# Attention pipeline of a recommender kernel: look-ahead of three stages shortened by one unit, field-pair copies moved to even slots, loop body of seven iterations

**Profiler page.** One profiled execution on the slowest core, in us unless ns is written; L12 is line 12 of the kernel. 1 busy time (PEld: TensorE's weight loads), 2 busy tenths in 40 slices (PEclk: granted clock), 3 DMA queues, 4 the chain that ended last, 5 costly groups with the idle time before them and its releaser, 6 DMA issues.

```text
span 7823.4 us, 418599 instructions
## 1 busy us (share of the span) xinstructions
PE 6801.1 (87%) x178304; PEld 4799.9 (61%) x178304; DVE 5420.2 (69%) x9929; ACT 4048.8 (52%) x7361; POOL 3828.0 (49%) x3976
## 2 busy tenths in 40 slices
PE   5888888888888888888888888888888889888887
PEld 3666666666666666666666666666666666666665
DVE  4766667677676676666676767766767677677776
ACT  3555455555555555555555555555554555555554
POOL 6454544545545445454454454544545545445450
PEclk9999999999999999999999999999999999999999
DMA  4555555555555555555555555555555555555554
GB/s 110 120 132 119 130 129 121 131 124 126 130 120 134 127 122 131 122 126 129 119 135 124 126 129 122 130 128 122 133 125 124 134 121 132 129 119 133 126 125 99
DMA packets 747582, 981.29 MB, mean 125 GB/s; under 512 B 179497, under 2 KB 594486, under 8 KB 746038
## 3 DMA queue, kind: packets, MB, share of 16 engines
q1 hardware_dynamic: 637494, 846.74, 44.3%
q0 software_dynamic: 108544, 109.34, 6.9%
HBM read 116.47 MB, written 0.07 MB: 15 GB/s over the span
## 4 chain that ended last, share of the span: by engine, by line
PE 34%; SPq 16%; issue 13%; POOL 10%; DMA 9%; ACT 8%; DVE 8%; ACTq 0%; POOLq 0%; another core or an unknown queue 0%; DVEq 0%
SPq L227 9%; PE s_ps L495 8%; POOL rows L318 8%; PE o_ps L481 7%; PE qk_ps L371 6%; DMA k_bd<-qk_sb 5%; SPq L239 4%; ACT qk_sb L516 4%; PE v_ps L389 4%; PE td_ps L438 3%; DMA pt_bd<-pt_sb 3%; DVE row_max L600 3%; DVE e_sb L602 3%; SPq L253 3%; PE o_ps L403 3%
## 5 line engine op out<-in xcount | busy, mean ns | idle before, releaser
L318 POOL DMA_INDIRECT rows<-in_table,idx_now x3328 | 3210.4, 965 | 1203.5 <-issue 1014.7
L600 DVE TENSOR_REDUCE row_max<-s_ps 128x16 f32<-128x416 f32 x1536 | 906.6, 590 | 2019.5 <-PE s_ps L495 1966.1
L509 ACT ACTIVATE e_sb<-e_sb 128x416 f32<-128x416 f32 x1536 | 845.3, 550 | 2379.9 <-DVE e_sb L602 2184.3
L371 PE MATMUL qk_ps<-x,w_k 64*64 64x416 f32 x6144 | 1444.0, 543 | 505.2 <-ACT x L566 320.6
L495 PE MATMUL s_ps<-k_bd,qk_sb 128*32 128x104 f32 x49152 | 1447.0, 257 | 236.6 <-DMA k_bd<-qk_sb 226.1
L481 PE MATMUL o_ps<-pt_bd,v_sb 128*32 128x104 f32 x49152 | 1462.9, 260 | 103.3 <-DMA pt_bd<-pt_sb 79.7
L389 PEld LDWEIGHTS v_ps<-w_v,x 64*64 64x64 f32 x49152 | 1112.9, 139 | 684.1 <-issue 676.3
L374 PE MATMUL qk_ps<-x,w_q 64*64 64x416 f32 x6144 | 1444.6, 547 | 0.0
L481 PEld LDWEIGHTS o_ps<-pt_bd,v_sb 128*32 128x32 f32 x49152 | 1106.1, 111 | 551.4 <-issue 438.5
L495 PEld LDWEIGHTS s_ps<-k_bd,qk_sb 128*32 128x32 f32 x49152 | 1184.6, 111 | 321.5 <-DMA k_bd<-qk_sb 298.1
L566 ACT ACTIVATE x<-o_ps 128x416 f32<-128x416 f32 x1536 | 802.5, 522 | 970.5 <-PE o_ps L481 846.2
(11 more groups left out here) (43 smaller groups left out, 3637.5 us busy)
## 6 DMA issues: line engine op xcount, KB each, us to landing
pt_bd<-pt_sb SPq DMA_DIRECT2D x3072, 128.0 KB
k_bd<-qk_sb SPq DMA_DIRECT2D x3072, 104.0 KB
x_dnn<-by_field SPq DMA_DIRECT2D x512, 128.0 KB
rows<-in_table,idx_now POOLq DMA_INDIRECT x3328
x_dnn<-by_field SPq DMA_DIRECT2D x256, 160.0 KB
x_all<-in_xt SPq DMA_DIRECT2D x64, 39.0 KB
idx_in<-in_idx SPq DMA_DIRECT2D x65, 26.0 KB, 2.9
w_emb<-in_w SPq DMA_DIRECT2D x2, 832.0 KB
```

Of the source, the lines that this page charges most:

```text
L318: pool.indirect_dma_start(out=rows[:, f, half], out_offset=None, in_=table, in_offset=bass.IndirectOffsetOnAxis(ap=idx_now[:, 2 * f + e:2 ...
L371: pe.matmul(qk_ps[halves[1 - e], 1, 0:COLS], w_k[half, l, :], src[half, c, :, 0:FIELDS], start=True, stop=True)
L600: dve.tensor_reduce(row_max[:, :], scores, AX, ALU.max).then_inc(max_done, 1)
```

**Old kernel.**

- time, median of 3: 7835.35 us (7834.94 to 7858.44)
- profiled execution, own time: 7825.11 us
- span in its profile: 7823.4 us
- mean granted TensorE clock: 0.965
- TensorE matmul busy: 6801.1 us (87%)
- VectorE busy: 5420.2 us (69%)
- ScalarE busy: 4048.8 us (52%)
- GpSimd busy: 3828.0 us (49%)
- SyncE's DMA queue, share of the 16 DMA engines: 44.3%
- slots (64 iterations of 24 units), pairs of slots: 1536, 768

**Reference program.**

```python
def _interacting_layer(att, wq, wk, wv, wres):
    q = _split_heads(jnp.einsum('bfe,eo->bfo', att, wq))
    k = _split_heads(jnp.einsum('bfe,eo->bfo', att, wk))
    v = _split_heads(jnp.einsum('bfe,eo->bfo', att, wv))
    scores = jnp.einsum('hbik,hbjk->hbij', q, k)
    attn = jax.nn.softmax(scores, axis=-1)
    out = jnp.einsum('hbij,hbjd->hbid', attn, v)
    ...
    out = out + jnp.einsum('bfe,eo->bfo', att, wres)
    return jax.nn.relu(out)
logit = jax.nn.relu(X @ lin_W + lin_b)
emb = emb_tables[jnp.arange(N_SPARSE), sparse_idx]
att = emb
for l in range(L):
    att = _interacting_layer(att, Wq[l], Wk[l], Wv[l], Wres[l])
...
h = jax.nn.relu(dnn_in @ dnn_W1 + dnn_b1)
h = jax.nn.relu(h @ dnn_W2 + dnn_b2)
stack = jnp.concatenate([att_flat, h], axis=-1)
return jax.nn.sigmoid(logit + stack @ out_W)
```

**Modification.** Queries and keys run six units ahead in place of seven, scores four in place of five, probabilities three in place of four. Both DMA groups of SyncE, keys and probabilities, depend on the parity of the unit and so move from even to odd slots; the twins' copies move from odd to even slots. The body of the loop holds seven iterations in place of one, and each engine's loop is made by its own `Fori`, without the back-edge hint.

```diff
-PROJ, SCORE, PROB, VALUE = 7, 5, 4, 1
+PROJ, SCORE, PROB, VALUE = 6, 4, 3, 1
...
-TWIN_SLOTS = ((13, 13, 13, 13), (15, 15, 15, 15), (17, 17, 19, 19))
+TWIN_SLOTS = ((12, 12, 12, 12), (14, 14, 14, 14), (18, 18, 20, 20))
...
+UNROLL = 7
...
         def over_slots(eng, slot):
             for s in range(FIRST, TURN):
                 slot(0, s)
-
-            with nc.Fori(0, ITERATIONS - 1, engines=bass.OrderedEngineSet([eng.engine]), hint_back_edge=True) as it:
-                for s in range(TURN, TURN + UNITS):
+            with eng.Fori(0, ITERATIONS - UNROLL, UNROLL) as it:
+                for s in range(TURN, TURN + UNROLL * UNITS):
                     slot(it, s)
             for s in range(TURN, TURN + UNITS):
                 slot(ITERATIONS - 1, s)
```

**After the run.** Run time went up by 34.1%.

| | before | after |
|---|---|---|
| time, median | 7846.9 us (7834.94 to 7879.97, 4 runs) | 10530.62 us (10511.27 to 10543.02, 4 runs) |
| ratio | | 1.3409, 95% interval 1.3359 to 1.3459 |
| span in the profile | 7823.4 us | 10526.1 us |
| one pair of slots (span / 768) | 10.19 us | 13.71 us |
| granted TensorE clock, mean | 0.965 | 0.861 |

A forecast was written before the change was run, and what follows sets the result against it. A loop through several engines, not TensorE, was taken as the bound; through both DMA groups 13.9 us times 768 gave 10,700 us, 10,200 with sooner landings; with 800 for the clock and 170 off for turns, 10,450 us was stated, range 9,900 to 11,300.

The forecast's parts named there:

- a loop that closes once in two slots: Scores, VectorE, ScalarE, SyncE's key DMAs, their landing, next scores: claimed to bound the kernel before, 10.2 us a pair.
- the loop through the probabilities: After the change, scores to scores through both DMA groups: 13.6 us quiet, 14.7 us beside twins, 13.9 us on average.
- the third, the landing: From first probability issue to their landing: 6.2 us, up to 0.7 us sooner at a lower DMA load.
- the second term: On SyncE, from key issue to probability issue: 2.8 us in a quiet stretch, 3.9 us beside twins' copies.
- the forecast's mix of the two: Quiet and twin values of the key-to-probability issue time, with four pairs of twelve taken as beside twins.
- the turns: Turns of the loop body: the longer body takes away 54 of 63, about 3 us each, saving 170 us.
- the clock's term: TensorE's lower clock after idling: if in each pair, output and scores about 1 us longer, 800 us in all.

**Why the prediction was right, and which of its terms were off.**

**The main cause.** A pair here is two neighbouring slots, in which SyncE sends one group of four DMAs with keys and one with probabilities. With the new distances the probabilities are sent in one odd slot and needed by the output matmuls in the next slot, in place of the one after it, and they go out in the same slot as the keys, behind them. TensorE waits for them in 765 of 768 pairs of slots, 2671.1 us in all against 79.7 us before, and as the scores stand behind the output matmuls in its order, everything that follows is late by that. The new distances and twins' slots alone, in the old loop, gave 10,461 us; the longer body alone gave 7,720 us against 7,835 us of the kernel before. The measured time of the change is 10,530.6 us, the forecast was 10,450 us, in a range of 9,900 to 11,300 us.

**Which loop bounds the kernel: right for the kernel after, overstated for the kernel before.** The prediction took as the bound not TensorE, busy 87%, but a loop that closes once in two slots, through scores, VectorE, ScalarE, SyncE and a landing. After the change TensorE is busy 72%, and the chain of waits goes through the probabilities' landing (19%) and both issues of SyncE (20% and 15%) over the whole span, with no landing of keys in it. In the kernel before this loop, closed by the keys' landing, ruled some pairs and not all. TensorE's matmuls waited for keys 235 times in 768 pairs, and TensorE's own work had the largest share of the chain:

```profile
PE s_ps L495 <- DMA k_bd<-qk_sb: 226.1, 235, 4.0
```

```profile
PE 34%; SPq 16%; issue 13%; POOL 10%; DMA 9%; ACT 8%; DVE 8%; ACTq 0%; POOLq 0%; another core or an unknown queue 0%; DVEq 0%
```

The forecast did not rest on that sentence, as its sum was made of the loop through the probabilities alone.

**How the loss divides.** Two things had to come together. With only the probabilities' distance shortened, and the two groups of DMAs in different slots, the kernel took 8,529 us (1.098 of the kernel before, against 0.985 with the old distance): a single slot alone costs some 11% of the old time. The other 24%, up to 1.341, come with the two groups in one slot and with what that brings; in the kernel with separate slots the keys were also freed from waiting for ScalarE's exponential, and queries, keys and scores kept their old distances, and the part of these in the 24% was not separated. With the probabilities ahead of the keys the kernel still took 10,214 us, and with the probabilities sent by ScalarE 10,128 us (these three kernels were each measured once). The order of the two and the issuing queue are thus a small part; by what is left, that both have to be sent and land within the slot is the large one. From the first issue of the first to the landing of the second it was 8.0 us in the mean with the keys first, 8.1 us with the probabilities first, and 7.4 us with two queues, where the DMA engines were 80 to 86% busy in the middle of it.

**The terms of a pair.** The means are taken over the pairs in which TensorE waited for probabilities, 725 of them, the first and last twenty of the run left out.

| from, to | forecast | one pair | mean |
|---|---|---|---|
| end of scores, first issue of keys | 2.8 us | 2.75 us | 2.8 us |
| first issue of keys, first of probabilities | 2.8 us, beside twins 3.9 us | 3.87 us | 3.2 us |
| first issue of probabilities, landing | 6.2 us, at a lower load 5.5 us | 4.27 us | 4.8 us |
| landing, end of scores | 1.8 us, and about 1 us for the clock | 3.17 us | 2.8 us |
| sum | | 14.06 us | 13.6 us |

Three terms came out, and the third, the landing, was some 0.7 us too long: 540 us in 768 pairs. The reason for the two values of the second term is not borne out. The pair with 3.87 us has none of the twins' copies (those of the gathered fields, on the same queue) near it (none between 5128 and 5236 us in SyncE's timeline); one of the eight issues is often long, with twins and without. That the forecast's mix of the two, 3.2 us, is the measured mean is luck.

**The stated time: closer than its sum.** The terms as written give 10,200 us, 800 us more for the clock and 170 us less for the turns: 10,830 us, or 10,030 us without the clock. The 10,450 us stated lie between, as if the clock came in half, and the prediction gave no reason for that. Measured were the clock's term in full (some 380 us more than counted), the landing shorter (540 us less) and nothing saved at the turns (170 us more). These errors nearly cancel, so that a miss of 0.8% is partly luck; with every term in full the same sum would have been 3% too long, still inside the range.

**TensorE's clock: the mechanism and its size right, its place in the sum halved.** The prediction asked for about 1 us more for output and scores at the lower of the clock's two levels, because at the turn of the old loop the clock stood at 0.50 behind a wait. After the change the window with output and scores behind a wait of 3.6 us was granted 0.55, and the two took 3.2 us in the pair of the table and 2.8 us in the mean, against 1.8 us in a pair of the kernel with separate slots, where the waits are 1.6 us in the mean; the mean clock fell from 0.965 to 0.861. The Trainium skill, page TensorE: Matmul & The Clock Gate, section HAM oscillation — how this bites in real kernels, describes this: a wait for a DMA between bursts lets the clock fall, and each burst pays again. The trace agrees: behind the wait for probabilities, output and scores were granted less than 0.75 in about 80% of the pairs.

**The turns of the loop: the step that missed.** The prediction took 170 us off for 54 turns less. In the old pipeline the longer body gives 115 us. Beside the new distances it gives nothing: 10,461 us with the short body, 10,531 us with the long one, ratios to the kernel before with overlapping intervals (1.3314 to 1.3401 and 1.3359 to 1.3459). The two profiles show where it went. TensorE's own starts at the turn fell from 212.0 to 28.9 us, but its wait for probabilities rose from 2551.6 to 2671.1 us: a delay at the turn had hidden in that wait. The mean clock was also a little lower, 0.861 against 0.870, with 66 us more in the matmuls of output and scores (3,620 against 3,554 us busy). That is the size of the 70 us between the two times, but it was not tested by a run.

**A gain without a term.** With queries and keys six units ahead in place of seven, TensorE no longer waits for the output of the layer before, 320.6 us in the kernel before. The prediction had no term for it; in the loop through the probabilities it is worth nothing.

**Two of the expectations behind it were wrong, in part for one reason.** With the probabilities first 9,600 us was expected, with ScalarE's queue 7,900 to 8,700 us. With the probabilities first, 4.5 us was taken for the keys' landing, and 4.9 us was measured in the mean; with two queues, 4.3 to 5.3 us for the probabilities' landing, and 6.5 us was measured. Both took the landing as a constant read where the group ahead was already in, but in these kernels it differed with what else was in flight; with two queues ScalarE's own issues (2.9 to 3.8 us in a pair) came on top, with 1819.8 us of waits of TensorE for its outputs.

**What to carry to other kernels.**

In a software pipeline count, for each transfer, the slots between its issue and its use, and ask what stands ahead of it on its queue in the same slot; a distance that looks generous can be one slot, and then the transfer joins the loop that sets the period. Add up that loop term by term from the chain of waits, from the end of one product to the end of the next, and compare it with the period before trusting busy shares; here the rows of one stretch gave the time of a 34% loss to within 3%, and the figure stated came to within 1% by errors that cancelled. If a distance must shrink, move the groups of DMAs into different slots (8,529 us) rather than reorder them (10,214 us) or give one to another engine (10,128 us).

**What the runs showed of the hardware.**

- One DMA's issue takes SyncE 0.56 to 0.65 us, but in a group of eight one issue is often longer, 1.1 to 1.7 us in the stretch shown (the fourth of the keys: 1.54 and 1.70 us). With two groups back to back this lies on the chain; its cause was not looked for.
- A group of four copies of 128 KB landed, in the mean of the pairs in which TensorE waited for it, 4.8 us after its first issue behind keys issued 3.2 us earlier, 5.3 us with the keys in another slot, and 6.5 us when keys went out beside it from another queue. Single pairs had 4.3, 4.5 and 6.7 us.
- Waits of TensorE of 3.3 to 4.0 us in the pairs from 5200 to 5260 us (3.5 us in the mean of the run) had the clock at its lower level behind most of them; the waits for probabilities in the kernel with the groups in two slots, 1.6 us each in the mean (1126.0 us, 694 times), left it at 0.958.
